# Twelve key products of a cross attention made ahead, in the waits of an earlier layer

## The edit

Twelve of the 26 key products (units 0 to 11) are made earlier: eight in `l2a`, in place of filler and around its transposes, and four around the queries of `l3x`. Both halves of a group are written back, with their bias, over the context columns they were made from, which nothing reads any more; the scores of these units read them from there. In `l3x` the four exponentials of a unit now follow one another, and a key copy, where there still is one, comes behind them; the transposes 0 stand ahead of the next scores and the others behind. The row sums of the last feed-forward's weights move from VectorE to ScalarE. Its ternary pieces start at unit 15 instead of 10, and three of twelve are made in the layers behind. The ternary pieces of block 1's feed-forward move later by two halves each, one of them as two quarters, into the attention and the feed-forward of block 1. Some filler matmuls are added in block 0 and in `l2a`.

```diff
+        def feed_forward_quarter(i, q):
+            part = slice(q * FW // 4, (q + 1) * FW // 4)
+            ins = tern_part("l1f", i, ffn1[i][:, part], tern_of(ffn1[i])[:, part], part1[:, 0:FW // 4])
...
         def l1x_vector():
...
-            feed_forward_weights(0, 1)
+            V.wait_ge(*product("l1f_sums"))
+            for m in range(3):
+                vlink(V.tensor_scalar(num(f"l1f_sc{m}"), ps[:, 7, m:m + 1], 1.0 / (FF * D), 1e-5, ALU.mult, ALU.add))
+            feed_forward_weights(0, 0)
             V.wait_ge(*l1x_product("olat"))
             V.tensor_copy(olat_sb[:, :, :].rearrange("p j t -> p (j t)"), ps[:, 5, :]).then_inc(S("l1x_copies"), 1)
-            feed_forward_weights(1, 0)
-            feed_forward_weights(1, 1)
+            feed_forward_weights(0, 1)
...
+        EARLY = 12
+        KEY_BANKS = (5, 7, 0, 1, 5, 7, 1, 2, 1, 3, 6, 7)
+
+        def early_keys_tensor(u0, u1):
+
+            for u in range(u0, u1):
+                m, n0, w = u % 2, 4 * P * (u // 2), 4 * P
+                if u >= 4:
+                    M.wait_ge(S("l3_key"), 2 * (u // 2) - 2)
+                for k in range(KC):
+                    ins = M.matmul(ps[:, KEY_BANKS[u], 0:w], wkv3[:, 0, k, m * P:(m + 1) * P], ctx_t[:, k, n0:n0 + w],
+                                   start=k == 0, stop=k == KC - 1)
+                ins.then_inc(S("l3_key_ps"), 1)
+
+        def early_keys_scalar(g):
+
+            A.wait_ge(S("l3_key_ps"), 2 * g + 2)
+            for m in range(KC):
+                n0, w = 4 * P * g, 4 * P
+                A.activation(ctx_t[:, m, n0:n0 + w], ps[:, KEY_BANKS[2 * g + m], 0:w], ACT.Identity,
+                             bias=cols[:, 6 + m:7 + m]).then_inc(S("l3_key"), 1)
...
         def l2a_tensor():
-            l3_values_tensor(NV_CUT[0], NV_CUT[1])
+            early_keys_tensor(0, 2)
             turn_tensor("l2a_h")
...
+            M.wait_ge(S("l3_key"), 2)
+            l3_values_tensor(NV_CUT[0], NV_CUT[1])
             heads_turn_rows_tensor("l2a")
+            early_keys_tensor(2, 3)
             l3_values_tensor(NV_CUT[1], NV_CUT[2])
             M.wait_ge(S("l3_val"), NV_CUT[2])
-            heads_tensor("l2a", lambda: keep_streaming(5), lambda: None)
-            keep_streaming(1)
+            M.wait_ge(S("heads_v"), 2 * (HEADS.index("l2a") + 1))
+            heads_tensor("l2a", lambda: early_keys_tensor(3, 5), lambda: early_keys_tensor(5, 6))
+            fill(3, 2)
             swap_tensor("l2a_amax", 1, amax_, 1, 0, 0)
+            early_keys_tensor(6, 7)
             turn_sides_tensor("l2a_o")
             M.wait_ge(*cols_of("l2a_o"))
             project_rows(0, wo2, 0, D).then_inc(S("projected"), 1)
+            early_keys_tensor(7, 8)
+            fill(3, 3)
...
         def l3x_scalar():
...
-            key_copy(0)
+            early_keys_scalar(4)
             for u in range(UNITS + 1):
...
                 if u < UNITS:
-                    exps(u, 0)
-                    exps(u, 1)
+                    for j in range(QUAD):
+                        exps(u, j)
+                if u == 0:
+                    early_keys_scalar(5)
+                if EARLY <= u + 1 < UNITS:
+                    key_copy(u + 1)
                 if u >= 1:
                     turned_out(u - 1, 3)
-                if u + 1 < UNITS:
-                    key_copy(u + 1)
-                if u < UNITS:
-                    exps(u, 2)
-                    exps(u, 3)
                 if u >= 3 and u % 2 == 1:
                     fade(u // 2)
+                if FFN3_SUMS <= u < FFN3_SUMS + 6:
+                    ffn3_sums(u - FFN3_SUMS)
...
         def l3x_tensor():
...
-            keys(0)
-            M.wait_ge(S("l3_key"), 1)
+            early_keys_tensor(8, 10)
             turn_tensor("l3x_h")
             queries()
+            early_keys_tensor(10, 11)
...
+            M.wait_ge(S("l3_key"), 10)
             for u in range(UNITS + 2):
                 if 1 <= u <= UNITS:
                     turn(u - 1, 0)
-                    turn(u - 1, 1)
                 if u < UNITS:
                     scores(u)
+                if u == 0:
+                    early_keys_tensor(11, 12)
                 if 1 <= u <= UNITS:
+                    turn(u - 1, 1)
                     turn(u - 1, 2)
                     turn(u - 1, 3)
-                if u + 1 < UNITS:
+                if EARLY <= u + 1 < UNITS:
                     keys(u + 1)
```

More of the change, by code:

```diff
@@ L270, in turn_vector, with fill, keep_streaming @@
             V.tensor_copy(ht[:, :, :] if dst is None else dst, ps[:, 6, 0:KC * T].rearrange("p (k t) -> p k t", k=KC)).then_inc(S("cols"), 1)
-        def keep_streaming(n, cols=256):
+        def fill(bank, n, cols=256):
             for _ in range(n):
-                M.matmul(ps[:, 5, 0:cols], ones[:, :], cst[:, 0:cols], start=True, stop=True)
+                M.matmul(ps[:, bank, 0:cols], ones[:, :], cst[:, 0:cols], start=True, stop=True)
+        def keep_streaming(n):
+            fill(5, n)
         def project_cols(bank, at, w, outs):
@@ L571, in l0x_tensor @@
             whole_scores_tensor("l0x", ht)
+            fill(5, 4)
             swap_tensor("whole_max", 1, num("mxv", 2), 2, 0)
+            fill(5, 3)
             whole_pv_tensor("l0x")
@@ L645, in l0a_tensor @@
             M.wait_ge(S("l0_w"), 80)
+            fill(2, 2)
             M.wait_ge(S("layers"), 1)
             bias_tensor(1, rows[:, 0:D], 2)
+            fill(2, 2)
             turn_tensor("l0a_h")
@@ L1016, in feed_forward_weights @@
                 V.wait_ge(S("ffn_tern"), i + 1)
+        def feed_forward_quarter(i, q):
+            part = slice(q * FW // 4, (q + 1) * FW // 4)
+            ins = tern_part("l1f", i, ffn1[i][:, part], tern_of(ffn1[i])[:, part], part1[:, 0:FW // 4])
+            if q < 3:
+                vlink(ins)
+            else:
+                ins.then_inc(S("ffn_tern"), 1)
+                V.wait_ge(S("ffn_tern"), i + 1)
         def l1x_vector():
@@ L1038, in l1x_vector @@
             V.tensor_copy(qcat_of[:, 4:8], ps[:, 4, :].rearrange("p (h c t) -> p h c t", h=4, c=2)).then_inc(S("l1x_qcat"), 1)
[L1039 to L1042, removed]
             V.wait_ge(*l1x_product("scores"))
@@ L1080, in l1x_scalar @@
             A.activation(junk1, ffn1[2], ACT.Abs, accum_out=num("l1f_rs2")).then_inc(S("l1f_rowsums"), 1)
-            l3_values_scalar(4, 5)
+            l3_values_scalar(4, 6)
             A.wait_ge(S("softmax_shifted"), 2)
             A.activation(p1[:, :, :], p1[:, :, :], ACT.Exp).then_inc(S("softmax_exp"), 1)
-            l3_values_scalar(5, 9)
+            l3_values_scalar(6, 9)
             A.wait_ge(*l1x_product("pturned1"))
@@ L1165, in l1a_vector @@
             turn_vector("l1a_h")
-            feed_forward_weights(2, 0)
+            feed_forward_weights(1, 0)
             V.wait_ge(S("attn_qk"), ATTNS.index("l1a") + 1)
@@ L1173, in l1a_vector @@
                                    ALU.add).then_inc(S("l1a_fm"), 1)
+            feed_forward_quarter(1, 2)
             V.wait_ge(*l1a_product("l1a_kv"))
@@ L1179, in l1a_vector @@
             V.memset(num("dummy"), 0.0).then_inc(S("l1a_kv_sb"), 1)
+            feed_forward_quarter(1, 3)
             V.wait_ge(*l1a_product("l1a_num"))
@@ L1267, in ffn_tensor @@
             M.wait_ge(S("ffn_hid_t"), FFNS.index(L) + 1)
-            M.wait_ge(S("ffn_tern"), 3 * FFNS.index(L) + 3)
             for k in range(FF // P):
+                if k == FF // P // 2:
+                    M.wait_ge(S("ffn_tern"), 3 * FFNS.index(L) + 3)
                 ins = M.matmul(ps[0:T, 6, P:P + D], ff_t[:, k, :], dn[:, k, :], start=k == 0, stop=k == FF // P - 1)
@@ L1299, in l1f_vector @@
             turn_vector("l1f_h", ht_int)
-            feed_forward_weights(2, 1)
+            feed_forward_weights(2, 0)
             ffn_hidden_vector("l1f")
             fake_quant(ff_h, ff_h, True, 1e-5, "ffn_hid", whole=True)
+            feed_forward_weights(2, 1)
             ffn_end_vector("l1f")
@@ L1563, in l2a_scalar @@
         def l2a_scalar():
+            early_keys_scalar(0)
             l3_values_scalar(NV_CUT[0], NV_CUT[1])
@@ L1567, in l2a_scalar @@
             pack_scalar(2)
-            heads_scalar("l2a")
+            heads_scalar("l2a", lambda: early_keys_scalar(1), lambda: (early_keys_scalar(2), early_keys_scalar(3)))
         def l2a_tensor():
-            l3_values_tensor(NV_CUT[0], NV_CUT[1])
+            early_keys_tensor(0, 2)
             turn_tensor("l2a_h")
@@ L1626, in l2f_tensor @@
             turn_tensor("l2f_h", parity=True)
-            M.wait_ge(S("l3_val"), NT)
+            M.wait_ge(S("l3_key"), 8)
             M.wait_ge(S("l2f_weights"), 4)
@@ L1693, in program, with out_bank3, keys_of, ffn3_tern @@
         tile3 = [sum(GROUP_TILES[:g]) for g in range(GROUPS)]
-        FFN3_SUMS, FFN3_SCALES, FFN3_TERN = 4, 9, 10
+        FFN3_SUMS, FFN3_SCALES, FFN3_TERN = 4, EARLY + 3, EARLY + 3
+        TERN_IN_L3X = 9
```

(67 more changed lines are left out.)

## What the kernel has to compute

```python
x = x + _L3_xattn_ref(_layernorm(x, axis=-1), ctx_2048, wq, bq, wkv, bkv, wp, bp)

def _L3_xattn_ref(x, cond, wq, bq, wkv, bkv, wp, bp):
    q = _qdq(x) @ _qdq(wq).T + bq
    kv = cond @ wkv.T + bkv
    k, v = jnp.split(kv, 2, axis=-1)
    ...
    scale = 1.0 / np.sqrt(Dh)
    attn = jax.nn.softmax(jnp.einsum('bnhd,bmhd->bhnm', q, k) * scale, axis=-1)
    o = jnp.einsum('bhnm,bmhd->bnhd', attn, v).reshape(B, N, C)
    out = _qdq(o) @ _qdq(wp).T + bp
    return out
```

```python
scale = jnp.mean(jnp.abs(w)) + EPS
wq = jnp.clip(jnp.round(w / scale), -1.0, 1.0) * scale
```

## The kernel as it stood

| | before |
|---|---|
| median of 3 runs | 544.34 us (543.52 to 547.68) |
| the profiled execution | 546.91 us, span 545.1 us |
| busy: PE, DVE, ACT | 440.1 us (81%), 356.0 us (65%), 207.5 us (38%) |
| chain that ended last | PE 45%, DVE 27%, issue 18%, ACT 7% |
| last cross attention | from about 316 to 502 us of the span |

### One profiled run, no edit

How to read it: one execution, slowest core, us unless ns; L and a number is a source line. 1 busy time by engine, 2 the same in 40 slices (tenths; PEclk the granted TensorE clock), 3 DMA queues, 4 the chain that set the end, 5 groups by cost and what they waited for, 6 DMA issues and landing times.

```text
span 545.1 us, 8334 instructions
## 1 busy us (share of the span) xinstructions
PE 440.1 (81%) x3101; PEld 258.4 (47%) x3101; DVE 356.0 (65%) x844; ACT 207.5 (38%) x497; POOL 22.7 (4%) x33
## 2 busy tenths in 40 slices
PE   2788989999878889698666868888888888877772
PEld 0255644454555664565342334555555555545441
DVE  4623448444467564785877748797788888775534
ACT  0030235322721342342220146666666666562010
POOL 0002720000000000000000000000000000000000
PEclk9979689999979998999765979999999999999975
DMA  8999997967200119209300080000000000000000
GB/s 264 373 349 411 319 317 281 350 221 303 77 1 0 39 36 348 90 2 366 135 1 1 5 328 0 1 2 2 1 1 2 1 2 2 1 1 2 1 0 5
DMA packets 27729, 63.26 MB, mean 116 GB/s; under 512 B 3975, under 2 KB 17192, under 8 KB 25514
## 3 DMA queue, kind: packets, MB, share of 16 engines
q1 hardware_dynamic: 27050, 61.99, 32.3%
q0 software_dynamic: 640, 0.74, 0.5%
HBM read 62.66 MB, written 0.07 MB: 115 GB/s over the span
## 4 chain that ended last, share of the span: by engine, by line
PE 45%; DVE 27%; issue 18%; ACT 7%; POOL 1%; DMA 1%; DVEq 0%; POOLq 0%; SPq 0%; ACTq 0%
PE ps L1902 5%; ACT scr L1838 5%; PE ps L812 4%; DVE scr L1759 4%; PE ps L1913 3%; PE ps L1535 3%; PE ps L1892 3%; PE ps L459 2%; PE ps L491 2%; PE ps L1925 2%; PE ps L830 2%; PE ps L834 2%; PE ps L1635 2%; PE ps L288 1%; ACT w L1829 1%
## 5 line engine op out<-in xcount | busy, mean ns | idle before, releaser
L1838 ACT ACTIVATE scr<-ps,scr 128x512 f32<-128x512 f32 (+1 forms) x104 | 68.3, 669 | 55.6 <-DVE scr L1760 45.8
L1759 DVE TENSOR_REDUCE scr<-ps 128x2 f32<-128x1024 f32 (+1 forms) x48 | 55.4, 1153 | 17.1 <-PE ps L1902 16.9
L1913 PE MATMUL ps<-cst,scr 128*128 128x128 f32 x392 | 53.9, 279 | 4.8 <-DVE w L1770 3.8
L1913 PEld LDWEIGHTS ps<-cst,scr 128*128 128x128 f32 x392 | 42.0, 141 | 29.6 <-issue 24.7
L1535 PE MATMUL ps<-kept,ctx_tm 128*128 128x256 f32 x196 | 50.4, 406 | 5.8 <-ACT ctx_v L1541 3.7
L1892 PE MATMUL ps<-ctx_tm,kept 128*128 128x512 f32 (+1 forms) x104 | 47.0, 575 | 0.0
L1535 PEld LDWEIGHTS ps<-kept,ctx_tm 128*128 128x128 f32 x196 | 37.7, 201 | 16.6 <-ACT ctx_v L1541 4.3
L1902 PE MATMUL ps<-w,scr 32*128 32x512 f32 (+1 forms) x208 | 29.3, 632 | 10.8 <-ACT scr L1838 9.5
L1541 ACT ACTIVATE ctx_v<-ps 128x256 f32<-128x256 f32 x49 | 18.6, 382 | 36.2 <-PE ps L1535 35.9
L459 PE MATMUL ps<-ctx_tm,ht 128*64 128x512 f32 (+1 forms) x104 | 26.7, 659 | 4.2 <-DMA ctx_tm<-in_ctx_t 3.7
L256 POOL TENSOR_TENSOR sm<-sm,half_m 64x1 f32<-64x1 f32 x13 | 7.1, 544 | 505.2 <-DVE sm L244 494.4
(11 more groups left out here) (402 smaller groups left out, 756.8 us busy)
## 6 DMA issues: line engine op xcount, KB each, us to landing
r<-in_experts_in SPq DMA_DIRECT2D x16, 768.0 KB, 4.8
ctx_tm<-in_ctx_t SPq DMA_DIRECT2D x12, 512.0 KB, 9.2
ctx_v<-in_ctx SPq DMA_DIRECT2D x12, 512.0 KB, 9.7
r<-in_experts_out SPq DMA_DIRECT2D x16, 384.0 KB, 3.3
r<-in_ctx SPq DMA_DIRECT2D x12, 512.0 KB, 8.7
ctx_v<-in_l1x_w SPq DMA_DIRECT2D x1, 2560.0 KB, 13.9
ctx_v<-in_l1x_w SPq DMA_DIRECT2D x1, 1280.0 KB, 12.8
w<-in_l_w SPq DMA_DIRECT2D x1, 1088.0 KB
```

The costliest lines, as they stand in the source:

```text
L1759: vlink(V.tensor_reduce(gmax3[:, 2 * i:2 * i + 2], scores, X, ALU.max, negate=True))
L1838: A.activation(prob3[u % 2][:, j, 0:width3(u)], ps[:, j, 0:width3(u)], ACT.Exp, bias=nrun3[:, g, h:h + 1], accum_out=sums3[:, g, h:h + 1]) ...
L1913: ins = M.transpose(ps[:, 4 + j % 2, i * P:(i + 1) * P], prob3[u % 2][:, j, i * P:(i + 1) * P], ident)
```

## Timing with the edit

The kernel now needs 3.2% less time.

The kernel after takes 527.89 us (median of 3, 524.91 to 529.75) against 544.34 us: a ratio of 0.968, 95% interval 0.958 to 0.977. Timed again on another chip beside three of the experiments it took 525.68 us against 547.8 us, 0.959 (0.954 to 0.965). So the gain is 16.5 us in the first series and 22.1 us in the second; the two profiled executions differ by 22.0 us of span.

A forecast was written before the change was run, and what follows sets the result against it. It took the last cross attention's loop of scores, maxima and four exponentials as the bound, TensorE close behind (busy 23.1 of 26 us). Sum: 544.3 - 12 - 2 - 2 + 2.5 - 1, about 530 us; 80% range 523 to 537.

The forecast's parts named there:

- The two largest gains: Last cross attention, units 0 to 11: 12 us saved; next, 2 us each for late units and block 1's ternary pieces.
- the delays: Layer 2's attention: 2 us from eight key products at low clock, and 0.5 us for the product ahead of the first scores.
- The main cause: Last cross attention, units 0 to 11: a turn falls from about 6.9 to about 5.8 us, saving 12 x 1.0, 12 us.
- Which resource the moved key product frees: Units 0 to 11: 1.72 us of TensorE work and one 0.7 us key copy leave a turn; TensorE keeps some 4.6 us.
- Late units: Last cross attention from unit 12: key copy behind the exponentials, TensorE at 6.2 us; 0.2 us for each of 8, 2 us.
- The ternary pieces of block 1: End of layer 1 cross attention: pieces of 2.2 us on VectorE's chain, two go into waits; about 2 us saved.
- The eight key products in block 2's attention: Layer 2's attention, clock 0.50 to 0.78: a product takes up to 3.4 us instead of 1.7; 2 us of delay.
- The forecast's strongest rival: Layer 2 keys at half clock push the chain 14 us, last cross attention's loop stays VectorE-bound at 6.6; 551 us; slower: 0.02.
- The product ahead of the first scores: A key product ahead of the first scores, counted as 0.5 us of delay.
- The clock behind block 2's attention: Behind layer 2's attention: busier TensorE may regain its clock for the 4.5 us stretch at 0.54; 1 us saved.

## Looking back

### Why the prediction was right

It forecast 530 us and 527.89 us were measured. The direction and the main mechanism held; how near the number came is partly luck. The forecast gain was 14.3 us. In the first series it was 16.5 us, in the second, on another chip, 22.1 us, and the profiles differ by 22.0 us. The two largest gains were sized too small and the delays too large; the filler in block 0, which the forecast left out, took something back.

- **The main cause: the loop from scores to exponentials, 5.58 us, sets the pace of the last cross attention's first units, which took 6.9 us before.** The kernel before took 83.2 us from the first scores to those of unit 12, the one after 67.9 us: 15.3 us less, 1.27 us a unit, where the forecast had 12 us, 1.0 a unit. The term was too small. Its parts, 1.14 + 1.41 + 2.75 + 0.4, add up to 5.70 us; it called this 5.8 and the difference to 6.9 us 1.0. The trace has 5.58 us: the exponentials took 2.70 us in place of 2.75, and the handovers 0.33 in place of 0.4. And 0.7 us of the 15.3 is a sum of weight rows that now runs behind these units. Both parts of the change are needed for this pace. With the keys made inside the stage but the exponentials together, TensorE is busy 95% of the time, a unit takes 6.4 to 6.7 us and the kernel 535.1 us. With the keys early but the copy between the exponentials, a unit takes 6.07 us, and late units 7.06 us, and the kernel 536.4 us. Both together: 525.7 us in the same series.
- **Which resource the moved key product frees: TensorE, not ScalarE.** The forecast named 1.72 us of TensorE work and a 0.7 us copy, and said that what was left was the loop, with TensorE at some 4.6 us. Four filler matmuls in the place of the product, with no copy on ScalarE, put nine of the ten units that had them back to 6.4 to 6.6 us (535.1 us in all). Without them TensorE was busy 28.9 of 34.3 us in six early units, 4.8 us a unit.
- **The exponentials on ScalarE.** In the run with the old order the copy of 0.6 us between the second and the third exponential put their starts 1.14 us apart, where 0.66 us are usual. The Trainium skill, TensorE: Matmul & The Clock Gate, "Architectural detail: the array is 16× 32×32, not 1× 128×128", calls the queues of ScalarE and VectorE strictly first in, first out, while TensorE may pull weight loads ahead; by that rule, where a copy stands in the program decides what it delays, and this trace agrees, with its 0.48 us.
- **Late units, 2 us forecast, 0.2 us for each of eight.** From the scores of unit 12 to the end of the layer the stage fell from 99.8 to 97.8 us, and TensorE was busy 32.6 of 34.3 us there. The sum held, its parts did not: an ordinary late unit fell by about 0.35 us, from 6.65 and 7.15 us by turns to 6.4 and 6.7, and one unit rose by 1.3 us with the sum of weight rows moved into it.
- **The ternary pieces of block 1, 2 us forecast.** The sign was right; size and place were not. Block 1's cross attention fell by 5.6 us. With the pieces put back alone, it grew from 27.7 to 32.2 us and the kernel by 4.4 us. The forecast looked only at the layer's end, where 1 us of it lies. The other 3.5 us come, by the timelines, from the piece that stood ahead of the softmax: it kept the exponential and so TensorE waiting (2.88 us idle in place of 1.01), and eight transposes behind it took 1.91 us in place of 1.07, at a granted clock of 0.50 in place of 1.00. The pieces found room in the waits of the layers behind: block 1's attention and feed-forward took 15.3 and 16.7 us with them back in the cross attention, and 15.4 and 16.3 us without.
- **The eight key products in block 2's attention, 2 us of delay forecast, at half clock.** For the kernel after the size was too large, but the mechanism is there. The layer took 31.8 us before, 32.3 and 31.3 us after, and 31.6 us with the keys taken out of it alone. The forecast had a product at up to 3.4 us, from the clocks before. With the products in the waits the granted clock was 1.00 from 266 to 282 us (0.50 to 0.94 with them out), and most products took 1.9 us. Only the seventh, which stands ahead of a transpose that VectorE waits for, ran slower in most profiles. Over six profiles its time went from 1.96 to 3.76 us, VectorE's wait behind it from 0.49 to 2.39 us and the layer from 31.3 to 33.4 us. So the delay is up to 1.8 us and it comes from one product. The forecast's strongest rival, in which all eight push the chain and VectorE holds the loop at 6.6 us (551 us), did not come: VectorE was busy 27.9 of 34.3 us in the early units.
- **The product ahead of the first scores, 0.5 us forecast.** This step failed, no such cost shows: the first scores came 7.85 us after the layer's start, against 8.35 us before and 8.17 us with the keys made inside.
- **The clock behind block 2's attention, 1 us forecast.** Block 2's feed-forward fell from 19.7 to 17.7 us, but the reason is another than the forecast's, which was the key products. It is 17.9 us without them, with the filler, and 19.4 us with them and without the filler; its granted clock from 294 to 300 us was 1.00 with and 0.77 without the added filler (five matmuls, at the end of block 2's attention).
- **Not forecast: block 0's added filler.** The granted clock in 53 to 60 us was 1.00 with it and 0.50 without, and TensorE was done with its work there sooner. It then met a load of block 1's weights, stood idle 4.8 us until 65.1 us, and did what follows at a clock of 0.76, where the run without filler had 1.00. Block 0's attention took 23.3 and 25.5 us, and 22.1 us with the added filler out; but with the filler and the keys made inside it took 21.8 us, so that this filler costs time is likely and not shown. The Trainium skill, TensorE: Matmul & The Clock Gate, "Part 1: The HAM clock gate (the "warmup" mystery)", says that half rate is the default and activity releases it. The trace agrees: TensorE was busy 6.2 of 7 us in 46 to 53 us with the filler and 4.3 without, and the stretch behind ran at 1.00 and at 0.50; and the clock fell to 0.76 behind the idle time. The higher clock gave nothing here, as the wait for the load ended last.

What stays open: in two profiles of the same kernel the layers outside the last cross attention differ by 3.7 us, 2.1 us of it in block 0's attention, whose clock behind the wait for the load was 0.76 in one and 0.50 in the other. Why the two meet different clocks was not settled. Nor was it separated what the new order on ScalarE and what the row sums moved off VectorE each gave: with the keys inside the stage the first twelve units took 78.1 us, and 83.2 us in the kernel before, which has neither.

### What to carry to other kernels

When a loop and an engine stand close together, 6.9 us of chain and 6.2 us of TensorE work here, relieving one of the two gives only a part: of 15.3 us gained in twelve units, undoing one half alone cost 10.2 us and undoing the other 7.0 us. Work moved into the waits of a stage that another engine paces is free only as long as it ends inside them: of eight products here, the one ahead of a transpose that VectorE waits for cost up to 1.8 us when it ran at a low clock, and no cost shows for the others. See to it by that stage's own length, over several executions. Filler that raises the clock ahead of a load gave nothing here, as the load ended the wait, and the clock behind it was lower; in block 2, where it stood ahead of the next layer's products with no load in between, it gave 1.3 to 1.7 us.

### What was not expected of the hardware

- Moving one 2.2 us piece of VectorE out of the way of a softmax gave 3.5 us, by the timelines: the longer wait of TensorE had also cost it the pace of what came behind (1.91 us for eight transposes at a clock of 0.50, 1.07 us at 1.00).
- Without filler TensorE did 7.00 us of work in 7 us at a clock of 0.50; with it the same stretch ran at 1.00, and the next one held 1.18 us of work in 6 us, waiting for a transfer whose product started at 65.1 us; without the filler the same product started at 65.2 us, with no wait. In the six profiles with this filler the product started between 64.0 and 65.5 us. The faster clock bought only a longer wait.
- In block 2's attention the granted clock was 1.00 from 266 to 282 us in all six profiles with the key products in its waits, and 0.82 with filler there in their place.
- The key product and four filler matmuls in its place, each 1.9 us in TensorE's timeline, gave the same unit to 0.1 us (39.4 and 39.1 us for six). For the pace of this loop it made no difference what TensorE computed in that time.
